# A two-layer vision tower on one core: the last layer's opening reordered, table loads and filler products moved

## The chip, the cores and the metric

The kernel runs on one core of a Trainium2 chip. The metric is the device time of one execution in microseconds (us). Three executions of the kernel before took 309.43, 309.87 and 310.24 us; their median, 309.87 us, is the time that the change is compared with. A separate execution was taken with the profiler on, and all rows below come from that one.

## The reference

Sixteen images of 3x96x96 are cut into 36 patches each, projected to 192 features, and a class token is put in front: 37 tokens an image, 592 tokens in all. Then come two layers, each an attention and a feed-forward part with a residual:

```python
h = tok(x); h = concatenate([cls_tok, h])
h = h + L0_attn(layernorm(h))     # 12 heads, rotary tables, full softmax over the 37 tokens
h = h + L0_ffn(layernorm(h))      # 4 experts, exact gelu, the best expert of each token
h = h + L1_attn(layernorm(h))     # 12 heads, window of 6 tokens to each side
h = h + L1_ffn(layernorm(h))      # 16 experts, top 4 of each token, and its own inner residual
```

The last part is the one that the change is mostly about. With `y = layernorm(h)` it is

```python
t = y * rsqrt(mean(y * y) + EPS) * scale
g = t @ gate_w.T + gate_b
vals, idx = top_k(g, 4); w = softmax(vals) / 4
hid = t @ w1 + b1                       # 16 experts, a "glu" half and a "linear" half of 192
hid = min(glu, 7) * sigmoid(1.702 * glu) * (clip(linear, -7, 7) + 1)
out = y + 4 * sum over experts of w * (hid @ w2 + b2)
```

## The kernel before, in words

Each engine has its own program, in one order fixed in the source; engines meet only at counting semaphores. `x_hi`, `x_lo` and `x_rest` hold the normalized tokens transposed to features-by-tokens, each number split into a rounded part and a rest, so that a product over all 192 features takes five TensorE passes (`features`). A pass over half of the tokens (296 columns) is the unit of work on TensorE; five of them make a half of a unit.

`stay_busy(n)` (line 619) issues n products whose result nobody reads, on a constant tile `one`; each is two matmuls in the trace. `turn_rows(stage)` begins with `BUSY[stage]` of them and then transposes the five row tiles of a normalized `n`, each when VectorE has written it. Stage 0 precedes the first attention, 1 the first feed-forward part, 2 the second attention, 3 the last part.

`norm(stage)` on VectorE makes the normalized rows: rows of tiles 0 to 4 in turn (`row(t)`, line 1297), where the last waits for a power on GpSimd (`power`, line 473). `feature_hi(stage)` on ScalarE copies the four transposed pieces out of PSUM into `x_hi` and `x_rest`; `feature_lo(stage)` on VectorE subtracts the rounded parts to make `x_lo` and the lower part of `x_rest` (line 1255 is the helper for all such two-input operations). TensorE's first product of a stage waits for the first `x_lo` piece.

`load_table(f)` (line 1057) is an activation of one column, put where ScalarE is to fetch the table of function `f` ahead of its use. There are four functions with a table of their own: exp in the attentions and in the last gates, gelu in the first feed-forward part, and `Gelu_apprx_sigmoid` in the last. Copies and identities run under any of them.

The second attention on ScalarE (`attention(1)`, line 1065) copies two of the features three times over (`three_times`), loads the exp table, and makes 16 scaled copies of the keys (line 1079); TensorE's first scores wait for eight of these (`keys_act`), for GpSimd's keys (`kb_b`, line 487) and for VectorE's queries.

The last part. TensorE takes expert pairs as three units of 128 hidden features, each with a glu part (0) and a linear part (1), and each part in two halves of tokens (`up1_unit`, line 965). Between the two glu halves of unit 0 it turns the gate scores (`turn_scores`), from which VectorE finds the gates (`find_gates`, line 1663): the eight greatest of each row, the picks, the marks (`match_replace`), the differences to the greatest (`gap_ready`), the exponential on ScalarE (line 1178), product, sum, reciprocal, product (`gate_ready`). TensorE transposes the gates (`turn_gates`, line 930) after unit 1, ScalarE copies them out (`turned_gates`), VectorE makes their rest (`gates_lo`), and four products (`broadcast_gate`, line 948) spread the gates of pair 0 over all partitions, one bank for all four, each copied out by `keep_gate` before the next. The other pairs' gates come through DRAM. ScalarE's own order there is: score rows, five passes that make the residual `y` from `h` (line 1164, the reference's `y + ...`), `linear(0)`, the exponential, the table load, `swish(0)`, `turned_gates`, `linear(1)`, `swish(1)`, then gate copies between `swish` and `linear` of units 2 and 3; from unit 4 on a regular loop of `swish(unit)`, `hidden_hi(unit - 2)`, `linear(unit)`. PSUM banks of the up products are reused in the order of `UP_BANK`, so that a half of a unit can begin only when ScalarE or VectorE has read an earlier one (`free_up_bank`, line 956).

SyncE issues the loads in an order of its own, GpSimd issues the rounded copies of weights and computes their rests; no line of either is touched by the change. GpSimd's last additions (line 608) wait for the five residual passes.

Of the kernel before, what the change touches and what calls it, by code (L numbers as in the profile page):

```python
# [24 lines left out]
P = 128  # L25
# [25 lines left out]
EXPERTS1 = 16  # L51
TOP = 4
# [87 lines left out]
def vit_tower(nc, x, w_embed, start, early, late, mult, att0, att1, ffn0, ffn1, v_dram, out):  # L140
    ctx = ExitStack()
    with ctx:
# [472 lines left out]
        def _(pe):  # L615
# [332 lines left out]
            def broadcast_gate(expert, hf):  # L948

                if expert or hf:  # L950
# [3 lines left out]
                   True, True).then_inc(bc_done, 1)  # L954

            def free_up_bank(unit, part, hf):

                fill = 4 * unit + 2 * part + hf
                earlier = [f for f in range(fill) if UP_BANK[f] == UP_BANK[fill]]
                if earlier:  # L960
                    unit, at = divmod(earlier[-1], 4)
                    read = lin_read if at >= 2 else glu_ready if unit < 2 else act1_ready
                    pe.wait_ge(read, 2 * unit + at % 2 + 1)
# [26 lines left out]
            for unit in range(UNITS * PAIRS):  # L990
                p, u = divmod(unit, UNITS)
                if u == 0:
                    pe.wait_ge(up1_lo, p + 1)
                up1_unit(unit, 0, glu_done, (lambda: turn_scores(1, EXPERTS1, gate1_done)) if unit == 0 else None)

                if unit == 2:
                    pe.wait_ge(gt_lo, 2)
                    broadcast_gate(0, 0)
                elif unit == UNITS:
                    broadcast_gate(1, 1)  # L1000
                between = (lambda: broadcast_gate(0, 1)) if unit == 2 else None
                up1_unit(unit, 1, lin_done, between)
                if unit == 1:
                    turn_gates()
                elif unit == 2:
                    broadcast_gate(1, 0)
                elif unit == UNITS:
                    pe.wait_ge(bc_ready, 4)
                    pe.wait_ge(gt_rows, 2)
                    pe.wait_ge(act1_ready, 2 * UNITS)  # L1010
                    open_sums(0)
                    open_sums(1)
# [38 lines left out]
        def _(act):  # L1051
# [13 lines left out]
            def attention(layer):  # L1065
                s = A[layer]
                if layer == 0:
                    load_table(ACT.Exp)
                act.wait_ge(x_lo_ready, 4 * (2 * layer + 1))
                for k in range(layer, 3):  # L1070
                    copy(*three_times(k)).then_inc(s["x_thrice"], 1)
                if layer:
                    load_table(ACT.Exp)
                for hf in range(2):
# [63 lines left out]
            act.wait_ge(blank_ready, 9)  # L1138
            act.wait_ge(early_in, 16)
            feature_hi(0)  # L1140
            attention(0)
            feature_hi(1)
            load_table(ACT.Gelu)
            keep_rows(0, EXPERTS0)
            act.wait_ge(late_in, 16)
            for u in range(EXPERTS0 * CHUNKS0):
                if u >= 2:
                    act.wait_ge(hid0_lo_ready, u - 1)
                for hf in range(2):
                    act.wait_ge(up0_done, 2 * u + hf + 1)  # L1150
                    act.activation(hid0[:, u % 2, hf * HALF:(hf + 1) * HALF], up0_bank(u, hf), ACT.Gelu,  # L1151
                                   bias=cl[:, LATE_AT["b1"][0] + u:LATE_AT["b1"][0] + u + 1]).then_inc(hid0_ready, 1)
            feature_hi(2)
            attention(1)
# [6 lines left out]
            keep_rows(1, EXPERTS1)  # L1161
            act.wait_ge(shift_ready, 2)
            for t in range(TILES):
                act.activation(h[:, t, :], h[:, t, :], ACT.Identity, bias=shift[:, t:t + 1], scale=spread2[:, t:t + 1]).then_inc(y_ready, 1)
            act.wait_ge(lin_b1_ready, 1)
# [9 lines left out]

            linear(0)
            act.wait_ge(gap_ready, 1)
            act.activation(gate[:], gate[:], ACT.Exp).then_inc(exp_ready, 1)
            load_table(ACT.Gelu_apprx_sigmoid)

# [26 lines left out]
            def hidden_hi(unit):  # L1207
# [4 lines left out]
                copy(hid1_hi[:, slot, :], hid1[:, unit % 2, :]).then_inc(hid1_hi_ready, 1)  # L1212

            swish(0)
            turned_gates()
# [12 lines left out]
            for unit in range(UNITS + 1, UNITS * PAIRS):  # L1228
                swish(unit)
                hidden_hi(unit - 2)  # L1230
                linear(unit)
            for k in range(3):
                if k < 2:
# [17 lines left out]
        def _(dve):  # L1251
# [275 lines left out]

            def first_ones(layer, scores, picks, left, count, ready, ready_at):

# [3 lines left out]
                dve.wait_ge(top_ready, TILES * (layer + 1))  # L1533
                dve.tensor_copy(picks[:, :, 0:count], top8[:, :, 0:count]).then_inc(pick_ready, 1)
                dve.wait_ge(pick_ready, layer + 1)
                for t in range(TILES):
# [119 lines left out]
            def first_glu(unit):  # L1656

                for hf in range(2):
                    dve.wait_ge(glu_done, 2 * unit + hf + 1)
                    dve.tensor_scalar(glu[:, unit, hf * HALF:(hf + 1) * HALF], up_bank(unit, 0, hf), b1[:, unit:unit + 1], LIMIT,  # L1660
                                      add, ALU.min).then_inc(glu_ready, 1)

            def find_gates():

                dve.wait_ge(gate1_done, 1)
                shifted(ps[:, 7, :], EXPERTS1, s1, cut(cl, LATE_AT, "gate1_b"), s1_ready)
                first_ones(1, s1, pick1, s1_left, TOP, s1_ready, 2)
                tt(among[:], s1_left[:, :, 0:EXPERTS1], s1[:, :, 0:EXPERTS1], ALU.not_equal).then_inc(among_ready, 1)
                tt(gate[:], s1[:, :, 0:EXPERTS1], top8[:, :, 0:1].broadcast_to([P, TILES, EXPERTS1]), sub).then_inc(gap_ready, 1)
                first_glu(0)  # L1670
                dve.wait_ge(exp_ready, 1)
# [104 lines left out]
BUSY_AT_START = 6  # L1776
BUSY = [16, 5, 9, 8]
BUSY_BEFORE_OUTPUTS = 4
# [128 lines left out]
```

## Time and profile before

| | us |
|---|---|
| median of three runs (lowest, highest) | 309.87 (309.43, 310.24) |
| the profiled execution's own time | 309.24 |
| its span, first to last instruction | 307.4 |
| TensorE busy (share of the span) | 295.0 (96%) |
| VectorE busy | 235.2 (77%) |
| ScalarE busy | 151.4 (49%) |
| GpSimd busy | 120.7 (39%) |

The granted TensorE clock is 1.00 over the whole span. The two times differ by 1.84 us, which lies outside the first and last instruction. A busy TensorE is not one that does useful work: the filler products count as busy, 112 matmuls and 21.9 us in all. In the timelines a row gives the start, the duration, engine, line, operation, output and input, shapes and count; in brackets stands how long the engine sat idle before and what released it. Rows of several instructions are merged, and consecutive instructions overlap a little in their pipelines.

### The profile page before, as it was taken

The numbers are of one execution on the slowest core, as the hardware profiler recorded it, in microseconds if no ns is written. First come the engines' busy times: TensorE is split into PE (matmuls) and PEld (weight loads), VectorE is DVE, ScalarE is ACT, GpSimd is POOL, SyncE is SP. The second block draws the span as 40 slices with busy tenths as digits, with TensorE's granted clock in tenths as the row PEclk, the third lists the DMA queues.
The fourth block names the chain that finished last, engine by engine and source line by source line (L and its number), as shares of the span: only waits on it lengthen the run. The fifth ranks groups of instructions, "written<-read, shape, count | busy, mean of one in ns | idle before, by whom it ended". The sixth has DMA issues, their size and how long they took to land.

```text
span 307.4 us, 5927 instructions
## 1 busy us (share of the span) xinstructions
PE 295.0 (96%) x2299; PEld 275.7 (90%) x2299; DVE 235.2 (77%) x495; ACT 151.4 (49%) x305; POOL 120.7 (39%) x138
## 2 busy tenths in 40 slices
PE   7989999999999999999989999997999999999995
PEld 7988988886999999998878789887999999999994
DVE  3678966786979698898954568777979798796775
ACT  5628932417333333420891241687655555665561
POOL 5062296633500656102249421300556537451012
PEclk9999999999999999999999999999999999999999
DMA  7999336203006252004042500007797976935002
GB/s 252 418 367 328 99 121 241 93 0 104 0 2 249 111 177 106 2 0 143 2 141 92 192 3 2 1 0 222 227 299 212 277 251 181 318 105 161 0 2 59
DMA packets 12267, 42.76 MB, mean 139 GB/s; under 512 B 1392, under 2 KB 2112, under 8 KB 11600
## 3 DMA queue, kind: packets, MB, share of 16 engines
q1 hardware_dynamic: 8608, 27.37, 26.4%
q0 software_dynamic: 3536, 14.95, 14.6%
q8 instruction: 18, 0.29, 0.4%
q14 instruction: 9, 0.07, 0.1%
q10 hardware_dynamic: 96, 0.06, 0.1%
HBM read 41.89 MB, written 0.49 MB: 138 GB/s over the span
## 4 chain that ended last, share of the span: by engine, by line
PE 81%; DVE 10%; ACT 3%; issue 2%; DMA 1%; POOL 1%; SPq 0%; DVEq 0%; ACTq 0%
PE ps L617 77%; DVE hid_lo L1255 2%; PE ps L750 2%; DMA px_raw<-in_x 1%; PE ps L781 1%; DVE hn L1297 1%; DVE stats L1267 1%; DVE hn L1255 1%; DVE hid L1255 1%; ACT gate_bc L1053 1%; POOL rstd L473 1%; DVE hn L1631 1%; DVE prod L1692 1%; POOL factor L467 1%; ACT lin L1173 1%
## 5 line engine op out<-in xcount | busy, mean ns | idle before, releaser
L496 POOL TENSOR_TENSOR f<-f_raw,f 128x386 fp32r<-128x386 f32 (+2 forms) x76 | 75.1, 1017 | 80.3 <-DMA f<-in_ffn 43.7
L617 PE MATMUL ps<-x_hi,f 128*128 128x296 f32 x288 | 64.3, 304 | 1.0 <-ACT act L1204 1.0
L617 PE MATMUL ps<-x_rest,f 128*128 128x296 f32 x288 | 62.5, 298 | 0.0
L617 PE MATMUL ps<-f,hid_hi 128*128 128x384 f32 (+1 forms) x270 | 55.4, 325 | 0.8 <-DVE hid_lo L1255 0.4
L1255 DVE TENSOR_TENSOR hid_lo<-hid,hid_hi 128x592 fp32r<-128x592 f32 (+1 forms) x49 | 44.1, 903 | 12.6 <-ACT hid_hi L1053 11.8
L617 PEld LDWEIGHTS ps<-x_hi,f 128*128 128x128 f32 x288 | 45.9, 189 | 1.8 <-ACT act L1204 1.3
L617 PEld LDWEIGHTS ps<-x_rest,f 128*128 128x128 f32 x288 | 46.7, 188 | 0.0
L617 PEld LDWEIGHTS ps<-f,hid_hi 128*128 128x128 f32 x270 | 42.4, 181 | 1.3 <-DVE hid_lo L1255 0.7
L1151 ACT ACTIVATE hid<-ps,cl 128x296 f32<-128x296 f32 x48 | 24.3, 508 | 39.2 <-PE ps L617 32.3
L617 PE MATMUL ps<-x_lo,f 128*128 128x296 f32 x144 | 43.0, 299 | 0.0
L1204 ACT ACTIVATE act<-ps,cl 128x296 f32<-128x296 f32 x44 | 22.1, 508 | 35.9 <-PE ps L617 35.6
L617 PE MATMUL ps<-f,hid_lo 128*128 128x192 f32 (+1 forms) x240 | 39.0, 264 | 0.2 <-DVE hid_lo L1255 0.2
L617 PEld LDWEIGHTS ps<-f,hid_lo 128*128 128x128 f32 (+1 forms) x240 | 34.1, 182 | 1.3 <-issue 0.4
L617 PEld LDWEIGHTS ps<-x_lo,f 128*128 128x128 f32 x144 | 27.1, 188 | 0.0
L1692 DVE SCALAR_TENSOR_TENSOR prod<-act,lin 128x592 f32<-128x592 f32 (+1 forms) x25 | 22.3, 894 | 2.9 <-DVE lin L1697 0.5
L1255 DVE TENSOR_TENSOR hid<-prod,gate_bc 128x592 f32<-128x592 f32 (+1 forms) x25 | 20.8, 837 | 2.8 <-ACT gate_bc L1053 1.9
L617 PE MATMUL ps<-one 128*128 128x192 f32 x112 | 21.9, 347 | 0.9 <-POOL one L536 0.9
L1173 ACT ACTIVATE lin<-ps,lin_b 128x296 f32<-128x296 f32 x48 | 21.6, 502 | 0.2
L1092 ACT ACTIVATE probs<-probs 111x444 f32<-111x444 f32 (+1 forms) x12 | 6.9, 574 | 28.1 <-DVE probs L1255 28.1
L617 PEld LDWEIGHTS ps<-one 128*128 128x128 f32 x112 | 19.7, 203 | 1.1 <-POOL one L536 0.9
L1556 DVE CAST hid_hi<-hid 128x592 fp32r<-128x592 f32 x24 | 14.0, 585 | 7.7 <-ACT hid L1151 7.5
L1431 DVE TENSOR_REDUCE o_max<-ps 111x12 f32<-111x444 f32 (+1 forms) x12 | 7.4, 618 | 14.9 <-PE ps L617 14.9
(172 smaller groups left out, 525.2 us busy)
## 6 DMA issues: line engine op xcount, KB each, us to landing
f_raw<-in_ffn SPq DMA_DIRECT2D x8, 769.0 KB, 4.2
f<-in_ffn POOLq DMA_DIRECT2D x8, 769.0 KB, 4.8
f_raw<-in_ffn SPq DMA_DIRECT2D x4, 1344.0 KB, 6.1
f<-in_ffn POOLq DMA_DIRECT2D x4, 1344.0 KB, 7.5
gate_bc<-values_by_rows SPq DMA_DIRECT2D x14, 296.0 KB, 5.3
f_raw<-in_ffn SPq DMA_DIRECT2D x8, 288.0 KB, 6.0
f<-in_ffn POOLq DMA_DIRECT2D x8, 288.0 KB, 4.9
gate_bc<-values_by_rows SPq DMA_DIRECT2D x14, 148.0 KB, 6.3
```

Of the source, the lines that this page charges most:

```text
L467: pool.tensor_tensor(factor[:, lo:hi], spread2[:, lo:hi], minus_half[:, lo:hi], ALU.pow).then_inc(factor_ready, 1)
L496: last = pool.tensor_tensor(lo[:, at:to], raw[:, at:to], hi[:, at:to].bitcast(F32), ALU.subtract)
L617: return pe.matmul(o, lhs, rhs, start=start, stop=stop, skip_group_check=True)
L750: last = pe.transpose(ps[0:STACK, 5 + g % 2, r * STACK:r * STACK + m], probs[0:m, g % 2, r * TRIO:(r + 1) * TRIO, :].rearrange("p h k -> p ...
L1092: act.activation(probs[0:m, g % 2], probs[0:m, g % 2], ACT.Exp, scale=SCALE).then_inc(s["p_ready"], 1)
L1151: act.activation(hid0[:, u % 2, hf * HALF:(hf + 1) * HALF], up0_bank(u, hf), ACT.Gelu, bias=cl[:, LATE_AT["b1"][0] + u:LATE_AT["b1"][0] + ...
L1173: act.activation(lin[:, unit % 2, hf * HALF:(hf + 1) * HALF], up_bank(unit, 1, hf), ACT.Identity, bias=lin_b1[:, at:at + 1]).then_inc(lin_ ...
L1204: act.activation(act1[:, unit % 2, hf * HALF:(hf + 1) * HALF], up_bank(unit, 0, hf), ACT.Gelu_apprx_sigmoid, bias=cl[:, at:at + 1]).then_i ...
L1255: return dve.tensor_tensor(o, a, b, op)
L1431: dve.tensor_reduce(o_max[0:m, g % 2, :], sc, AX_X, ALU.max).then_inc(s["max_ready"], 1)
L1556: dve.tensor_copy(hid0_hi[:, u % 4, :], hid0[:, u % 2, :]).then_inc(hid0_hi_ready, 1)
L1692: return dve.scalar_tensor_tensor(out=o, in0=gelu, scalar=GELU_AT_LIMIT, in1=linear, op0=ALU.min, op1=mult)
```

## The change

Six edits, in source order. The longer context is left out.

```diff
+            def first_broadcast():
+                pe.wait_ge(gt_lo, 2)
+                broadcast_gate(0, 0)
...
-                up1_unit(unit, 0, glu_done, (lambda: turn_scores(1, EXPERTS1, gate1_done)) if unit == 0 else None)
+                up1_unit(unit, 0, glu_done, (lambda: turn_scores(1, EXPERTS1, gate1_done), None, first_broadcast)[unit] if unit < 3 else None)
+
+                if unit == UNITS:
+                    broadcast_gate(1, 1)
+                between = {1: turn_gates, 2: lambda: broadcast_gate(0, 1)}.get(unit)
+                up1_unit(unit, 1, lin_done, between)
                 if unit == 2:
-                    pe.wait_ge(gt_lo, 2)
-                    broadcast_gate(0, 0)
-                elif unit == UNITS:
-                    broadcast_gate(1, 1)
-                between = (lambda: broadcast_gate(0, 1)) if unit == 2 else None
-                up1_unit(unit, 1, lin_done, between)
-                if unit == 1:
-                    turn_gates()
-                elif unit == 2:
                     broadcast_gate(1, 0)
...
             def attention(layer):
-                if layer == 0:
-                    load_table(ACT.Exp)
...
-                if layer:
-                    load_table(ACT.Exp)
...
+            load_table(ACT.Exp)
             feature_hi(0)
             attention(0)
+            load_table(ACT.Gelu)
             feature_hi(1)
-            load_table(ACT.Gelu)
             keep_rows(0, EXPERTS0)
...
+            load_table(ACT.Exp)
             feature_hi(2)
             attention(1)
...
             keep_rows(1, EXPERTS1)
-            act.wait_ge(shift_ready, 2)
-            for t in range(TILES):
-                act.activation(h[:, t, :], h[:, t, :], ACT.Identity, bias=shift[:, t:t + 1], scale=spread2[:, t:t + 1]).then_inc(y_ready, 1)
+            act.wait_ge(gap_ready, 1)
+            act.activation(gate[:], gate[:], ACT.Exp).then_inc(exp_ready, 1)
+            load_table(ACT.Gelu_apprx_sigmoid)
             act.wait_ge(lin_b1_ready, 1)
...
-            linear(0)
-            act.wait_ge(gap_ready, 1)
-            act.activation(gate[:], gate[:], ACT.Exp).then_inc(exp_ready, 1)
-            load_table(ACT.Gelu_apprx_sigmoid)
+            def normed_rows(t):
+                act.wait_ge(shift_ready, 2)
+                act.activation(h[:, t, :], h[:, t, :], ACT.Identity, bias=shift[:, t:t + 1], scale=spread2[:, t:t + 1]).then_inc(y_ready, 1)
...
+            linear(0)
             swish(0)
             turned_gates()
             linear(1)
...
                 linear(unit)
+                if unit <= UNITS + TILES:
+                    normed_rows(unit - UNITS - 1)
...
+            def gaps():
+                tt(gate[:], s1[:, :, 0:EXPERTS1], top8[:, :, 0:1].broadcast_to([P, TILES, EXPERTS1]), sub).then_inc(gap_ready, 1)
+                first_glu(0)
+
             def find_gates():
...
-                first_ones(1, s1, pick1, s1_left, TOP, s1_ready, 2)
+                first_ones(1, s1, pick1, s1_left, TOP, s1_ready, 2, gaps)
                 tt(among[:], s1_left[:, :, 0:EXPERTS1], s1[:, :, 0:EXPERTS1], ALU.not_equal).then_inc(among_ready, 1)
-                tt(gate[:], s1[:, :, 0:EXPERTS1], top8[:, :, 0:1].broadcast_to([P, TILES, EXPERTS1]), sub).then_inc(gap_ready, 1)
-                first_glu(0)
                 dve.wait_ge(exp_ready, 1)
...
-BUSY = [16, 5, 9, 8]
+BUSY = [9, 5, 9, 8]
```

In words. In the last part TensorE turns the gates between the two linear halves of unit 1 instead of after them, and makes the first gate broadcast between the two glu halves of unit 2 instead of after them. VectorE computes the differences and the first glu (`gaps`, called inside `first_ones` right after the picks) ahead of the marks. ScalarE does the exponential and the load of the `Gelu_apprx_sigmoid` table first, then `linear(0)`; the five residual passes go into the regular loop, one after `linear` of units 4 to 8. Elsewhere the exp table is asked for before stage 0's and stage 2's features, the gelu table before stage 1's, and stage 0 begins with 9 filler products in place of 16.

## Rows read from the trace of the kernel before

**Rows 1.** The page: the chain that ended last, shares by engine.
```profile
PE 81%; DVE 10%; ACT 3%; issue 2%; DMA 1%; POOL 1%; SPq 0%; DVEq 0%; ACTq 0%
```
**Rows 2.** Timeline of TensorE (PE), 14 to 30 us.
```profile
15.63 5.45 PE L617 MATMUL ps<-one 128*128 128x192 f32 x32
20.91 0.27 PE L641 MATMUL ps<-ce,hn 128*128 128x128 f32 x1
...
22.93 0.51 PE L617 MATMUL ps<-x_hi,a 128*128 128x296 f32 x2 [0.84 <-ACT x_hi L1053]
```
**Rows 3.** Timeline of VectorE (DVE), 14 to 30 us.
```profile
18.30 0.67 DVE L1297 TENSOR_SCALAR hn<-hn,moments,rstd 128x192 f32<-128x192 f32 x2
...
22.27 0.56 DVE L1255 TENSOR_TENSOR x_lo<-ps,x_hi 128x384 fp32r<-128x384 f32 x1 [1.67 <-ACT x_hi L1053]
```
**Rows 4.** Timeline of VectorE, 63 to 86 us (stage 1).
```profile
68.48 0.67 DVE L1297 TENSOR_SCALAR hn<-hn,moments,rstd 128x192 f32<-128x192 f32 x2
...
70.68 0.55 DVE L1255 TENSOR_TENSOR x_lo<-ps,x_hi 128x384 fp32r<-128x384 f32 x1
```
**Rows 5.** Timeline of TensorE, 63 to 86 us (stage 1).
```profile
68.92 0.33 PE L641 MATMUL ps<-ce,hn 128*128 128x128 f32 x1 [0.49 <-DVE hn L1297]
...
74.05 0.43 PE L617 MATMUL ps<-x_rest,f 128*128 128x296 f32 x2
```
**Rows 6.** Busy us by stretch: PE, PEld, DVE, ACT, POOL, then clock, DMA share, GB/s.
```profile
22.93:27.50 4.57, 4.57 (x30) 4.14 (x30) 3.78 (x6) 3.47 (x5) 2.17 (x3) 1.00 0.78 264
144.60:147.10 2.50, 1.88 (x11) 0.90 (x11) 2.02 (x9) 1.06 (x3) 0.95 (x2) 1.00 0.49 193
203.76:211.87 8.11, 6.07 (x39) 5.10 (x37) 5.31 (x10) 7.75 (x20) 0.61 (x1) 1.00 0.35 99
```
**Rows 7.** Waits by releaser: us in total, times, longest us.
```profile
ACT x_hi L1053 <- PE ps L641: 16.4, 6, 8.5
```
**Rows 8.** Timeline of ScalarE (ACT), 60 to 80 us.
```profile
73.90 1.12 ACT L1151 ACTIVATE hid<-ps,cl 128x296 f32<-128x296 f32 x2
```
**Rows 9.** Timeline of ScalarE, 134 to 172 us (stage 2).
```profile
151.73 1.28 ACT L1057 ACT_TABLE_LOAD   x1
...
153.13 7.03 ACT L1079 ACTIVATE kb_a<-k_a,ce 128x296 f32<-128x296 f32 x16
```
**Rows 10.** Timeline of TensorE, 134 to 172 us.
```profile
156.80 0.42 PE L617 MATMUL ps<-cm_hi 37*111 37x444 f32 x1 [0.89 <-issue]
```
**Rows 11.** Timeline of ScalarE, 184 to 216 us (the last part opens).
```profile
197.27 2.29 ACT L1164 ACTIVATE hn<-hn,shift,spread 128x192 f32<-128x192 f32 x5
...
200.94 1.28 ACT L1057 ACT_TABLE_LOAD   x1
...
203.76 0.70 ACT L1053 ACTIVATE gate_t<-ps 16x512 fp32r<-16x512 f32 x2 [0.74 <-PE ps L935]
204.37 0.87 ACT L1173 ACTIVATE lin<-ps,lin_b 128x296 f32<-128x296 f32 x2
205.15 0.68 ACT L1197 ACTIVATE act<-glu 128x592 f32<-128x592 f32 x1
```
**Rows 12.** Timeline of VectorE, 184 to 216 us.
```profile
198.89 0.17 DVE L1534 COPY pick<-top 128x20 f32<-128x20 f32 x1
...
201.90 0.24 DVE L1255 TENSOR_TENSOR gate<-gate,gate_sum 128x80 f32<-128x80 f32 x1
```
**Rows 13.** Timeline of TensorE, 184 to 216 us.
```profile
202.32 0.44 PE L617 MATMUL ps<-x_hi,f 128*128 128x296 f32 x2
...
203.00 0.67 PE L935 MATMUL ps<-ce,gate 128*16 128x128 f32 x5
...
208.24 0.40 PE L617 MATMUL ps<-gate_t,cm_hi 128*128 128x296 f32 x1 [0.68 <-ACT gate_bc L1053]
...
211.87 0.54 PE L617 MATMUL ps<-x_hi,f 128*128 128x296 f32 x2 [1.04 <-ACT act L1204]
```
**Rows 14.** Timeline of ScalarE, 210 to 240 us (the regular loop).
```profile
220.15 0.51 ACT L1204 ACTIVATE act<-ps,cl 128x296 f32<-128x296 f32 x1 [1.56 <-PE ps L617]
```

More of the change, by code:

```diff
@@ L1526, in shifted, with first_ones @@
                        bias[0:m].unsqueeze(1).broadcast_to([m, hi - lo, experts]), add).then_inc(sem_, 1)
-            def first_ones(layer, scores, picks, left, count, ready, ready_at):
+            def first_ones(layer, scores, picks, left, count, ready, ready_at, meanwhile=None):
                 dve.wait_ge(ready, ready_at)
@@ L1534, in first_ones @@
                 dve.tensor_copy(picks[:, :, 0:count], top8[:, :, 0:count]).then_inc(pick_ready, 1)
+                if meanwhile:
+                    meanwhile()
                 dve.wait_ge(pick_ready, layer + 1)
```

## The prediction

> **What bounds the kernel now.** I read the page first: its table of engines, then the chain that ended last [rows 1]. TensorE holds 81% of that chain, so only time in which TensorE stands still, or works for nothing, can be won, and the question at each edit is what TensorE is waiting for there. VectorE's 10% and ScalarE's 3% say that such places exist: the openings of the stages. Next I read the timelines of the engines around each edited line, looking for the bracket of idle time in a TensorE row and the row of the engine named in it. Three places show one. At 22.93 us TensorE starts the first attention after 0.84 idle and, before that, 5.45 us of filler [rows 2]. At 156.80 it starts the second attention's scores after 0.89 idle [rows 10]. Between 203.76 and 211.87 it is busy for 6.07 of 8.11 us while ScalarE is busy for 7.75 [rows 6]: here ScalarE sets the pace.
>
> **Part 1: 9 filler products in place of 16.** The 16 products are 32 matmuls from 15.63 to 20.91, (20.91 - 15.63) / 32 = 0.165 us each [rows 2]. The first transpose comes at 20.91, though VectorE had begun its tile at 18.30 [rows 3]: the filler itself holds the transposes back. Nine products take 18 x 0.165 = 2.97 us and end at 18.60. What is late next is VectorE. Stage 1 shows the same steps with a short filler, so I lay it over stage 0: there the first transpose comes 68.92 - 68.48 = 0.44 after the first row's start [rows 4, 5], here at 18.74, so nine products end 0.14 before they would be in the way. There the first `x_lo` piece ends at 70.68 + 0.55 = 71.23, which is 2.75 after the first row's start [rows 4]; here at 21.05. Before it ended at 22.27 + 0.56 = 22.83 [rows 3]. So TensorE's start at 22.93 [rows 2] moves 1.78 us ahead. Everything after it in the first attention waits for products, copies and each other, not for a load or a clock time, and the shift carries through. Bounds: 0, if another chain holds the opening as long; above, 2.31, the seven products' own 14 x 0.165. I take 1.78, since stage 1 shows each step of it.
>
> **Part 2: gelu table before stage 1's features.** The load goes into idle time: ScalarE waits for transposes 16.4 us in six places, the longest 8.5 [rows 7], and one load with its one-column activation takes 153.13 - 151.73 = 1.40 [rows 9]. The score rows come sooner, but what VectorE needs, the first hidden unit, hangs on TensorE: its second half of products ends at about 74.05 + 0.43 = 74.48 [rows 5], and two passes of 1.12 us from 73.90 [rows 8] end 0.54 after that, about one pass. Nothing comes sooner; I take 0. Bounds: 0 to 0.1, and below nothing if the load should not fit into the wait, up to 1.40 lost.
>
> **Part 3: exp table before stage 0's and stage 2's features.** In stage 2 the load stands between the copies and the 16 key passes, 151.73 to 153.13 [rows 9]. Each key pass takes 7.03 / 16 = 0.44, so the eighth ends at about 156.65, and TensorE's scores start at 156.80 [rows 10]: the wait is for these. Without the load the eighth ends 1.40 sooner, at 155.25, but TensorE is with its value products until 156.80 - 0.89 = 155.91. So 0.89 is won and 0.51 stays unused. What is late next is TensorE itself. The moved load lies in the wait for stage 2's transposes, the 8.5 us [rows 7]; without that cover it would cost its 1.40. The keys of GpSimd and the queries of VectorE are read by the same scores; if one of them is the last arrival, less is won, down to 0. I take 0.89. In stage 0 the trace shows no load of its own, only the one-column activation, moved ahead into another wait: 0.
>
> **Part 4: the opening of the last part.** ScalarE's stretch from 203.76 on is nearly solid [rows 6], so it shifts as a whole with its first instruction, the copy of the turned gates, which waited 0.74 for the transposes [rows 11]. TensorE turned the gates at 203.00; between the linear halves of unit 1 it can do so at 202.32 [rows 13], 0.68 sooner. Three things must be there by then.
>
> The gates: VectorE had them at 201.90 + 0.24 = 202.14 [rows 12]. The new order has the same instructions, with glu and differences ahead of the marks, so the end stays at about 202.15, 0.17 ahead.
>
> ScalarE: the differences start when the picks end, 198.89 + 0.17 = 199.06, and take about 0.24 like the last product of the same 80 columns [rows 12]: 199.30. The exponential of 80 columns I bound by a residual pass of 192, 2.29 / 5 = 0.46 [rows 11]; then table and activation 1.40 [rows 9], `linear(0)` 0.87 like `linear(1)`, `swish(0)` 0.68 like `swish(1)` [rows 11]: 202.71. The turned gates come at 202.32 + 0.76 (203.76 - 203.00) = 203.08. ScalarE is there with 0.37 to spare. Behind its new wait for the differences stand the table, `linear(0)` and `swish(0)`; `linear(0)` frees the banks of unit 1's last half and unit 2's first, which TensorE wants only after the turned gates, and it ends at about 202.0.
>
> The broadcasts: VectorE's rest of the gates comes 0.68 sooner as well; the first broadcast still waits for it, with half of unit 2's glu products now behind it instead of ahead. That half is used by `swish(2)`, which comes later than both. What is late next is ScalarE again, with its gate copies: the waits before 208.24 and 211.87 [rows 13] remain, shifted. I take 0.68. Bounds: 0, if gates or ScalarE come later than worked out; 0.8, if the earlier glu also ends a short wait for a bank in unit 1.
>
> The residual passes do not count as won: ScalarE does them at 197.27 to 199.56 [rows 11], when it would now wait for the differences until 199.30. In the loop each costs 0.46 per unit, and there ScalarE waits 1.56 for TensorE in every unit [rows 14], so they are hidden; without that cover five cost 2.29. Their late readers, GpSimd's and VectorE's last additions, come some 60 us after. No step of the change issues or passes a load.
>
> The load of the table is the dearest item of that slack. The Trainium skill (ScalarE: Activation LUTs, "What ACT_TABLE_LOAD costs") puts a switch at about 2.66 us, the load and a drain. Rows 9 and 11 show the load alone, and the next work 1.40 after its start; by the page's price ScalarE would be 0.89 late for the turned gates, and the gain of this part would turn into a loss of 0.21.
>
> **Sum.** 1.78 + 0 + 0.89 + 0.68 = 3.35 us. The profiled execution took 309.24, so it would take 305.89 (its span 307.4 - 3.35 = 304.05 and the 1.84 outside). The median of the runs shown is 0.63 above that execution; the forecast for the median is 309.87 - 3.35 = 306.52, say 306.5.
>
> **Rivals.** *The clock falls.* The engine that did filler until 20.91 now has only ten transposes between 18.60 and 21.15. If the granted clock falls from 2.4 to 1.2 GHz there, the opening of the attention, 4.57 us busy for 4.57 at clock 1.00 [rows 6], doubles: 4.57 lost against 3.35 won, 1.22 slower than before, 311.1. It decides from 3.35 us of full-clock work done at the lower level. Against it: before stage 2, which has nine products already, TensorE is busy for 1.88 of 2.50 us, transposes and little else, and the clock stays at 1.00 [rows 6]. The Trainium skill (TensorE: Matmul & The Clock Gate, "Part 1: The HAM clock gate") calls the throttled state the default that activity lifts; this rule speaks against taking filler away, and the row of stage 2 is where the trace shows no fall. Chance 0.05.
>
> *The last part gives nothing*: the gates or ScalarE come later than the turned place wants, 0.17 and 0.37 being thin, and the half unit is lost again to a wait: 1.78 + 0.89 won, 307.2. For it: the margins; against it: the rows give both as met. 0.15, of which 0.02 is a longer hold by the table load (from 1.40 + 0.37 + 0.68 = 2.45 us on nothing is left).
>
> *The opening is held by another chain*: something at a fixed time, such as GpSimd's work after 20.6 us, slows VectorE or takes the shorter filler's place. Only 0.89 + 0.68 won, 308.3. Against it: stage 1's steps. 0.07.
>
> *The scores wait for other keys*: part 3 gives nothing: 1.78 + 0.68, 307.4. Against it: the releaser fits the eighth key pass to 0.15 us. 0.05.
>
> **How the numbers follow.** My forecast, all three gains, has 0.68. Its own range is 305.9 to 307.1, for the spread of the runs shown and the 0.1 of some terms. The range for 8 in 10 reaches to the cases without one gain and leaves out the clock and half of the case at 308.3: 305.7 to 308.0. A measurement of this kernel can tell about 0.3%, 0.93 us, from no change: faster means below 308.94. The forecast and the last three rivals lie there, 0.95; of these I take 0.04 off to no change for two of them coming together. Faster 0.91, same 0.04, slower 0.05.
>
> **What would show it.** Part 1 right: the first transposes near 18.75, the first attention product near 21.15, clock 1.00 there. Part 3 right: no idle time ahead of the first scores, and the load within the wait before stage 2's features. Part 4 right: the turned gates' copy some 0.7 us sooner after stage 3's transposes than before, and the same two waits in TensorE after it. Parts 1 and 3 fall if TensorE's idle time only moves a row further down; the whole falls if the clock in the stretch after 21 us is below 1.00.

## The result, and the profile after

The changed kernel takes 306.31 us (median of 5 runs, 305.80 to 306.32). The kernel before, run beside it, takes 309.61 (5 runs, 309.43 to 310.24). The ratio is 0.988, with a 95% interval of 0.9865 to 0.9896. It is faster by 3.30 us, the difference of the medians; the forecast was 3.35 less, and 306.5. In the experiments below a single execution is now and then some us longer than the rest of its kernel (310.27 in one set of eight whose others end at 306.68), which widens an interval.

The profiled execution took 306.32 us, its span 304.5, at a clock of 1.00 throughout. The page of the kernel after, its first part and its chain of waits:

```profile
PE 293.4 (96%) x2285; PEld 273.1 (90%) x2285; DVE 235.3 (77%) x495; ACT 151.5 (50%) x305; POOL 122.7 (40%) x138
...
PE 81%; DVE 10%; ACT 3%; POOL 2%; DMA 1%; issue 1%; SPq 0%; DVEq 0%; ACTq 0%; POOLq 0%
```

The chain is still TensorE's, in nearly the same shares as in [rows 1]: what went were pieces of idle time and filler on one chain, no bound was replaced. To see where, cut both traces at the same seven instructions of TensorE and compare the stretches between them. In us, each number being the difference of two starts in a timeline:

```
                                                      before    after   difference
first filler product -> first attention product         7.30     5.54     -1.76
first attention product -> filler of stage 2          118.43   118.30     -0.13
filler of stage 2 -> first scores of attention 2       15.44    14.49     -0.95
first scores -> first product on x_rest, stage 3       38.87    38.92     +0.05
that product -> first opening sums (gate_t, cm_hi)     16.99    16.28     -0.71
opening sums -> last products                          90.09    90.09      0.00
```

That is 3.50 us less. The spans differ by only 2.9, because in this execution the filler starts at 16.20 and not at 15.63: TensorE waits longer for the patch rows ahead of it. The view of waits by releaser (us in total, times, longest) of the kernel after shows it:

```profile
PE ps L617 <- ACT px_hi L1052: 1.4, 2, 1.1
```

Before, that wait took 0.9 in all. The change doesn't touch these loads, and in the seven experiments below that have a filler it starts anywhere between 15.41 and 15.94. VectorE begins its first normalized rows later by as much, at 18.87 against 18.30 [rows 3]. So I put the 0.57 down to the loads of this execution; the other four executions, with spans of 303.9 to 304.4, have no trace that would show it. What the change did stands in the rows of the table.

**Opening of the first attention.** Timeline of TensorE (start, us, engine, line, operation), kernel after, against [rows 2]:

```profile
16.20 3.15 PE L617 MATMUL ps<-one 128*128 128x192 f32 x18
19.40 0.30 PE L641 MATMUL ps<-ce,hn 128*128 128x128 f32 x1
...
21.23 0.29 PE L641 MATMUL ps<-ce,hn 80*128 80x80 f32 x1 [0.39 <-DVE hn L1296]
...
21.74 0.51 PE L617 MATMUL ps<-x_hi,a 128*128 128x296 f32 x2
```

The transposes now follow the filler after 3.20 us, and the bracket ahead of the first attention product is gone. The one bracket left is 0.39 before the last transpose, for VectorE's last rows. The chain of waits of the kernel after, cut to this stretch (start, us, what), goes through VectorE and GpSimd; before, it ran through TensorE's products without a break from 7.46 to 21.08, the filler among them:

```profile
18.87 0.67 DVE hn L1296 x2
...
20.14 0.63 POOL rstd L473
...
20.79 0.39 DVE hn L1296
```

**Second attention.** Timelines of ScalarE and of TensorE, kernel after, against [rows 9, 10]:

```profile
135.97 1.28 ACT L1056 ACT_TABLE_LOAD   x1
...
144.46 0.49 ACT L1052 ACTIVATE x_hi<-ps 128x384 fp32r<-128x384 f32 x1 [6.99 <-PE ps L641]
...
150.31 7.03 ACT L1074 ACTIVATE kb_a<-k_a,ce 128x296 f32<-128x296 f32 x16
```
```profile
154.24 0.36 PE L617 MATMUL ps<-a,thrice_rest 128*111 128x192 f32 x2
154.53 0.45 PE L617 MATMUL ps<-cm_hi 37*111 37x444 f32 x1
```

The load lies wholly in the wait for the transposes, of which 6.99 are left. The scores follow the value products with no bracket.

**Opening of the last part.** Timelines of ScalarE, VectorE and TensorE, kernel after, against [rows 11 to 13]:

```profile
197.03 0.27 ACT L1160 ACTIVATE gate<-gate 128x80 f32<-128x80 f32 x1 [1.89 <-DVE gate L1254]
197.32 1.28 ACT L1056 ACT_TABLE_LOAD   x1
...
198.72 0.89 ACT L1170 ACTIVATE lin<-ps,lin_b 128x296 f32<-128x296 f32 x2
199.50 0.69 ACT L1193 ACTIVATE act<-glu 128x592 f32<-128x592 f32 x1
200.84 0.70 ACT L1052 ACTIVATE gate_t<-ps 16x512 fp32r<-16x512 f32 x2 [0.64 <-PE ps L935]
```
```profile
196.76 0.23 DVE L1254 TENSOR_TENSOR gate<-s,top 128x80 f32<-128x80 f32 x1
196.91 0.95 DVE L1661 TENSOR_SCALAR glu<-ps,cl 128x296 f32<-128x296 f32 x2
...
199.76 0.24 DVE L1254 TENSOR_TENSOR gate<-gate,gate_sum 128x80 f32<-128x80 f32 x1
```
```profile
199.62 0.43 PE L617 MATMUL ps<-x_rest,f 128*128 128x296 f32 x2
200.06 0.68 PE L935 MATMUL ps<-ce,gate 128*16 128x128 f32 x5
...
205.31 0.40 PE L617 MATMUL ps<-gate_t,cm_hi 128*128 128x296 f32 x1 [0.41 <-ACT gate_bc L1052]
...
208.95 0.54 PE L617 MATMUL ps<-x_hi,f 128*128 128x296 f32 x2 [1.04 <-ACT act L1200]
```

The gates are turned 200.06 - 193.45 = 6.61 us after the first product on `x_rest`; before it was 203.00 - 195.67 = 7.33. From there to the opening sums both take the same, 209.73 - 200.06 = 9.67 and 212.66 - 203.00 = 9.66. So the whole 0.7 is the place of the transposes, and behind it ScalarE sets the pace as before. Busy time by stretch, kernel after (us; PE, PEld, DVE, ACT, POOL; clock, DMA share, GB/s), against [rows 6]:

```profile
21.74:26.31 4.57, 4.57 (x30) 4.13 (x30) 3.78 (x6) 3.63 (x5) 3.96 (x4) 1.00 0.74 274
200.84:208.95 8.11, 6.47 (x45) 5.74 (x43) 5.35 (x11) 7.76 (x20) 0.61 (x1) 1.00 0.32 101
```

### The profile page after: what moved, and what is told of

Read it like the earlier page. It is cut to its first block, busy times and chain, and to the rows that moved or that the text cites. A ratio compares the mean times of both kernels' runs of the same rounds, so it can differ in the third digit from the quotient of the medians.

```text
span 304.5 us, 5899 instructions
## 1 busy us (share of the span) xinstructions
PE 293.4 (96%) x2285; PEld 273.1 (90%) x2285; DVE 235.3 (77%) x495; ACT 151.5 (50%) x305; POOL 122.7 (40%) x138
## 4 chain that ended last, share of the span: by engine, by line
PE 81%; DVE 10%; ACT 3%; POOL 2%; DMA 1%; issue 1%; SPq 0%; DVEq 0%; ACTq 0%; POOLq 0%
PE ps L617 78%; PE ps L750 2%; DMA w_raw<-in_w_embed 1%; DVE hn L1296 1%; DVE stats L1266 1%; DVE hid_lo L1254 1%; PE ps L781 1%; DVE hn L1254 1%; POOL rstd L473 1%; DVE hid L1254 1%; ACT gate_bc L1052 1%; DVE hn L1632 1%; DVE prod L1695 1%; POOL factor L467 1%; DVE hid_hi L1557 0%
## 5 line engine op out<-in xcount | busy, mean ns | idle before, releaser
L496 POOL TENSOR_TENSOR f<-f_raw,f 128x386 fp32r<-128x386 f32 (+2 forms) x76 | 77.6, 1049 | 78.2 <-DMA f<-in_ffn 53.3
L1254 DVE TENSOR_TENSOR hid<-prod,gate_bc 128x592 f32<-128x592 f32 (+1 forms) x25 | 22.7, 911 | 3.1 <-ACT gate_bc L1052 1.9
L1557 DVE CAST hid_hi<-hid 128x592 fp32r<-128x592 f32 x24 | 14.9, 619 | 8.3 <-ACT hid L1147 8.2
L617 PE MATMUL ps<-one 128*128 128x192 f32 x98 | 19.5, 349 | 0.9 <-POOL one L536 0.9
L617 PE MATMUL ps<-kb_a,qz_a 128*111 128x296 f32 (+1 forms) x64 | 18.6, 424 | 0.0
L617 PEld LDWEIGHTS ps<-one 128*128 128x128 f32 x98 | 17.3, 205 | 1.1 <-POOL one L536 0.9
```

The source lines that it names most:

```text
L496: last = pool.tensor_tensor(lo[:, at:to], raw[:, at:to], hi[:, at:to].bitcast(F32), ALU.subtract)
L617: return pe.matmul(o, lhs, rhs, start=start, stop=stop, skip_group_check=True)
L1254: return dve.tensor_tensor(o, a, b, op)
L1557: dve.tensor_copy(hid0_hi[:, u % 4, :], hid0[:, u % 2, :]).then_inc(hid0_hi_ready, 1)
```

## The experiments

All are timed against the kernel before on the same chip, with its median at 309.49 for the first four and at 309.61 for the last four. The question of the first four was which edit carries which term; of the next two, whether the filler's rival and the free term were real; the last two attack the wait that the change left. The two medians of the kernel before differ by 0.12, so differences of medians between the first four and the changed kernel are good to no better than that.

**The filler alone undone.** The changed kernel with

```
-BUSY = [9, 5, 9, 8]
+BUSY = [16, 5, 9, 8]
```

> The changed kernel with 16 filler products at stage 0 again, all else kept. Theory (the filler held the transposes back, and what is won there is carried to the end): 1.76 us slower than the changed kernel, which took 7.30 - 5.54 = 1.76 less from the first filler to the first attention product; so about 308.1 where the changed kernel takes 306.3. Rival (the opening's gain is given back to a later wait, and the rest comes from elsewhere): no slower than 306.6. In the trace: the first transpose about 5.3 us after the first filler, not 3.2.

Measured: 307.71 us (307.47 to 309.35), ratio 0.9952 (0.9936 to 0.9967). Timeline of TensorE in this kernel:

```profile
15.65 5.45 PE L617 MATMUL ps<-one 128*128 128x192 f32 x32
20.93 0.27 PE L641 MATMUL ps<-ce,hn 128*128 128x128 f32 x1
...
22.86 0.51 PE L617 MATMUL ps<-x_hi,a 128*128 128x296 f32 x2 [0.75 <-ACT x_hi L1052]
```

The long filler and the idle time behind it are back, and the stretch takes 7.21 in place of 5.54: 1.67. By the medians it is 1.40, or 1.52 with each kernel set against the kernel before beside it. The stretch is still 0.09 shorter than in the kernel before: ScalarE's first copy of the transposed rows starts 6.03 after the filler's start (21.68 - 15.65) and not 6.12 (21.75 - 15.63). Why isn't shown; the moved one-column activation did not stand in its way, since in the kernel before it comes at 22.95, behind all four copies. So 1.67 of the 1.76 belongs to the filler.

**The exp load put back between the copies and the key passes of stage 2.**

```
+                if layer:
+                    load_table(ACT.Exp)
...
-            load_table(ACT.Exp)
             feature_hi(2)
```

> The changed kernel with the second attention's exp table asked for after the copies again. Theory (the scores wait for the eighth key pass, and the load stands ahead of it): idle time of about 0.9 us before TensorE's first scores returns, 0.9 to 1.0 us slower than the changed kernel, about 307.3. Rival (other keys or queries, or later waits, hold the scores about as long): less than 0.3 us slower.

Measured: 307.16 us (306.66 to 307.98), ratio 0.9928 (0.9916 to 0.994). Timelines of ScalarE and TensorE in this kernel:

```profile
150.27 1.28 ACT L1056 ACT_TABLE_LOAD   x1
...
151.68 7.03 ACT L1076 ACTIVATE kb_a<-k_a,ce 128x296 f32<-128x296 f32 x16
```
```profile
155.34 0.42 PE L617 MATMUL ps<-cm_hi 37*111 37x444 f32 x1 [0.89 <-issue]
```

The 0.89 is back, and the stretch takes 15.45 against 14.49, 0.96 more. The 0.07 between the two is how a bracket is counted: it begins at the modelled end of the product before, and in the changed kernel the scores start 154.24 + 0.36 - 154.53 = 0.07 ahead of that end.

**TensorE's order alone undone:** the gates turned after unit 1, the first broadcast after unit 2's glu halves; ScalarE's and VectorE's new order kept.

```
-                between = {1: turn_gates, 2: lambda: broadcast_gate(0, 1)}.get(unit)
+                between = (lambda: broadcast_gate(0, 1)) if unit == 2 else None
                 up1_unit(unit, 1, lin_done, between)
-                if unit == 2:
+                if unit == 1:
+                    turn_gates()
...
```

> The changed kernel with TensorE's gate transposes after unit 1 and its first broadcast after unit 2's glu halves again; ScalarE's and VectorE's new orders kept. Theory (TensorE's place for the transposes sets when ScalarE's chain of gate copies starts): 0.6 to 0.7 us slower than the changed kernel, about 307.0. Rival (ScalarE's new order, exponential and table first, carries the gain of the last part): no slower, within 0.2 us.

Measured: 306.80 us (306.54 to 306.96), ratio 0.9913 (0.99 to 0.9926). Timeline of TensorE in this kernel, and of the kernel before one row of the waits by releaser, that of TensorE's weight loads (PEld):

```profile
200.63 0.67 PE L935 MATMUL ps<-ce,gate 128*16 128x128 f32 x5
```
```profile
PEld ps L617 <- DVE glu L1660: 0.2, 1, 0.2
```

From the first product on `x_rest` to the opening sums it takes 16.79, against 16.28 in the changed kernel and 16.99 in the one before. The four other experiments that keep all edits of the last part as they are (16 or 0 filler products, either table load put back) take 16.27 or 16.28, so differences of a few hundredths can be read here. The expectation missed by a little: 0.51 is lost, not the 0.6 to 0.7 named. The new orders of ScalarE and VectorE are worth the other 0.20 by themselves here. It lies ahead of the turn: the gates are turned 200.63 - 193.50 = 7.13 after the first product on `x_rest`, where the kernel before took 7.33. What has gone is the wait of TensorE in unit 1 for a bank that VectorE's first glu reads, the 0.2 in the row above, which stands neither in this kernel nor in the changed one: the new order of VectorE does that glu sooner.

**The other way round:** the kernel before with TensorE's new order, 9 filler products and the moved table loads, but ScalarE's and VectorE's last part as before.

```
+                between = {1: turn_gates, 2: lambda: broadcast_gate(0, 1)}.get(unit)
...
-BUSY = [16, 5, 9, 8]
+BUSY = [9, 5, 9, 8]
```

> The kernel before with TensorE's new order, the 9 filler products and the moved table loads, but ScalarE's and VectorE's order in the last part as before: residual passes first, linear(0), then exponential and table load; differences and glu after the marks. Theory (TensorE's place alone carries it; in the old order ScalarE is through with swish(0) at 203.02 of its own clock and the turned gates would come at 203.08): within 0.2 us of the changed kernel, about 306.4. Rival (without ScalarE's new order it is late for the turned gates): 0.4 to 0.7 us slower than the changed kernel.

Measured: 306.35 us (306.14 to 310.27, 8 runs), ratio 0.9909 (0.9875 to 0.9942); the stretch takes 16.31, 0.03 more than with everything. The interval is wide, so the reading goes by the median and the stretch. ScalarE's timeline in this kernel:

```profile
195.12 2.29 ACT L1161 ACTIVATE hn<-hn,shift,spread 128x192 f32<-128x192 f32 x5
197.48 1.13 ACT L1170 ACTIVATE lin<-ps,lin_b 128x296 f32<-128x296 f32 x2
198.51 0.26 ACT L1175 ACTIVATE gate<-gate 128x80 f32<-128x80 f32 x1
198.79 1.28 ACT L1056 ACT_TABLE_LOAD   x1
...
200.19 0.68 ACT L1194 ACTIVATE act<-glu 128x592 f32<-128x592 f32 x1
200.93 0.71 ACT L1052 ACTIVATE gate_t<-ps 16x512 fp32r<-16x512 f32 x2
```

With five residual passes and `linear(0)` ahead of the exponential, ScalarE is through with `swish(0)` at 200.87, and the turned gates come at 200.93. It has 0.06 to spare where the changed kernel has 0.64. So TensorE's place for the gates carries Part 4: alone it is worth 16.99 - 16.31 = 0.68. The new orders of ScalarE and VectorE are worth 0.03 on top of it but 0.20 without it, so the gains do not add. Here TensorE still waits 0.2 for the bank, and comes to the turn when the gates are there; in the changed kernel it comes sooner and waits for the gates.

**No filler at all,** for the rival of the clock: `BUSY = [0, 5, 9, 8]`.

> The changed kernel with no filler product at stage 0 (9 become 0). TensorE then idles about 3 us after the patch products and does only ten transposes until the first attention product. Theory (VectorE's rows set the transposes; filler at this place gives nothing but the clock, and the clock stays): the attention product comes 5.4 to 5.6 us after the last patch product as in the changed kernel, the time within 0.3 us of it, clock 1.00. Rival (the clock falls to its lower level without filler): granted clock well below 1.00 between about 19 and 26 us, the opening products take up to twice as long, 1 to 4.6 us slower than the changed kernel.

Measured: 307.29 us (306.06 to 307.57), ratio 0.9916 (0.9902 to 0.9931). Timeline of TensorE and busy time by stretch in this kernel:

```profile
15.61 0.25 PE L617 MATMUL ps<-w_split,px_lo 128*80 128x192 f32 x1
19.19 0.45 PE L641 MATMUL ps<-ce,hn 128*128 128x128 f32 x1 [3.33 <-DVE hn L1296]
...
21.71 0.83 PE L617 MATMUL ps<-x_hi,a 128*128 128x296 f32 x2 [0.17 <-issue]
```
```profile
15.86:19.19 3.33, 0.01 (x1) 0.03 (x1) 3.17 (x16) 0.95 (x2) 1.54 (x3) 0.92 1.01 344
19.19:21.71 2.52, 2.35 (x10) 1.63 (x11) 1.95 (x8) 1.12 (x4) 1.47 (x3) 0.50 0.98 388
21.71:25.53 3.82, 3.82 (x16) 3.82 (x16) 2.11 (x5) 2.80 (x4) 3.77 (x4) 0.51 0.69 279
25.53:28.93 3.40, 3.40 (x27) 3.40 (x27) 3.33 (x4) 3.23 (x4) 0.00 (x0) 1.00 1.01 345
```

The expectation's theory missed and its rival came true. TensorE stands still for 3.33 us, and then the granted clock is 0.50, its level of 1.2 GHz, through the ten transposes and the first three groups of attention products, and 1.00 again from 25.53 on. From the last patch product to the first attention product it takes 6.10 (15.61 to 21.71), in the changed kernel 5.63 (16.11 to 21.74). Not all of the 0.47 is the clock. VectorE's timeline in this kernel:

```profile
18.67 0.67 DVE L1296 TENSOR_SCALAR hn<-hn,moments,rstd 128x192 f32<-128x192 f32 x2
```

Its first normalized rows begin 3.06 after the last patch product, in the changed kernel 2.76 (16.11 to 18.87), because an operation on the attention's weights, late by a load, held VectorE until 15.46. From these rows to the first attention product it is 3.04 here and 2.87 there: 0.17 for slow transposes. The three groups take 3.82; in the changed kernel the same three take 24.14 - 21.74 = 2.40. Of these 1.42, between 0.9 and 1.2 is still there at stage 2's filler (119.51 against 118.3 to 118.6 in the other kernels). By the medians it loses 1.32 to the next kernel below, which differs from the changed one by nothing measurable; its six executions spread from 306.06 to 307.57, and the one in the trace is the longest. So the rival's mechanism is real: the clock was down when the transposes began, after TensorE had stood still. Nine products are enough to keep it off. The Trainium skill (TensorE: Matmul & The Clock Gate, "Part 1: The HAM clock gate") has the low level as the one that the chip falls back to when TensorE is not busy; the trace agrees, with 0.50 after 3.33 us of nothing.

**The gelu load put back behind stage 1's features.**

```
-            load_table(ACT.Gelu)
             feature_hi(1)
+            load_table(ACT.Gelu)
```

> The changed kernel with the gelu table asked for after stage 1's features again. Theory (TensorE's second half of the first hidden unit comes later than ScalarE in either order): within 0.15 us of the changed kernel, 306.3. Rival (the load holds up the score rows and the first hidden unit): 0.3 to 1.4 us slower.

Measured: 305.97 us (305.86 to 306.31), ratio 0.9886 (0.9873 to 0.9899), which is not told apart from the changed kernel's 0.988. Timelines of ScalarE, first the changed kernel, then this one:

```profile
63.01 1.28 ACT L1056 ACT_TABLE_LOAD   x1
...
68.83 0.49 ACT L1052 ACTIVATE x_hi<-ps 128x384 fp32r<-128x384 f32 x1 [4.33 <-PE ps L641]
...
72.71 1.12 ACT L1147 ACTIVATE hid<-ps,cl 128x296 f32<-128x296 f32 x2 [0.34 <-PE ps L617]
```
```profile
68.28 0.49 ACT L1052 ACTIVATE x_hi<-ps 128x384 fp32r<-128x384 f32 x1 [5.84 <-PE ps L641]
...
69.99 1.28 ACT L1056 ACT_TABLE_LOAD   x1
...
72.16 1.12 ACT L1147 ACTIVATE hid<-ps,cl 128x296 f32<-128x296 f32 x2
```

The first hidden unit starts 3.88 us after the features in both (72.71 - 68.83, 72.16 - 68.28): with the load moved ahead ScalarE waits 0.34 for TensorE there, with the load behind the features that time goes to the load. Part 2 is worth nothing, as forecast.

**ScalarE's small gate copies given to VectorE.** TensorE's last wait of the opening, 1.04, hangs on ScalarE, busy for 7.76 of 8.11 us. Four of its copies there fill the mixed gate plane from 64 partitions. VectorE can make them, one per expert, from the plane beside it:

```
...
-                copy(gate_bc[:, expert, cols], ps[:, 7, 0:HALF])
-                copy(gate_bc[mix, 2, cols], ps[mix, 7, 0:HALF]).then_inc(bc_ready, 1)
+                copy(gate_bc[:, expert, cols], ps[:, 7, 0:HALF]).then_inc(bc_ready, 1)
...
+            def keep_mix(expert):
+                dve.wait_ge(bc_ready, 2 * expert + 2)
+                mix = slice(expert * REST, (expert + 1) * REST)
+                dve.tensor_copy(gate_bc[mix, 2, :], gate_bc[mix, expert, :]).then_inc(mix_ready, 1)
...
```

> The changed kernel, with the four copies of half a bank (64 partitions) that keep_gate makes for the third unit taken off ScalarE; VectorE makes them from the copy in SBUF, one of 592 columns an expert, after it has multiplied units 0 and 1. Theory (from the turned gates to the products of unit 3, ScalarE's chain sets the pace, and four copies of about 0.3 us each in it cost as much): TensorE's last wait there ends 1.0 to 1.3 us sooner, time 305.1 to 305.3. Rival (VectorE's products or the gates' rest come next and hold it): less than 0.4 us faster.

Measured: 305.03 us (305.00 to 305.31), ratio 0.9856 (0.9843 to 0.9869); the interval ends below that of the kernel measured beside it that equals the changed one (0.9873 to 0.9899). TensorE's timeline in this kernel:

```profile
204.72 0.40 PE L618 MATMUL ps<-gate_t,cm_hi 128*128 128x296 f32 x1
...
207.52 0.55 PE L618 MATMUL ps<-x_hi,f 128*128 128x296 f32 x2 [0.23 <-ACT act L1200]
```

The wait of 0.41 is gone, that of 1.04 is down to 0.23, and the stretch to the opening sums takes 15.16, 1.12 less. ScalarE did set the pace there.

**The same, with the second half of the first glu behind the marks,** so that the gates come before TensorE wants them:

```
...
+                first_glu(0, [0])
...
+                first_glu(0, [1])
                 dve.wait_ge(exp_ready, 1)
...
```

> As e7_mix_on_dve, and the second half of the first glu goes after the marks instead of before them, where VectorE waits for its own result. In the changed kernel the gates were ready about 0.15 us after TensorE could have turned them. Theory: the turned gates 0.1 us sooner, so 0.1 us faster than e7_mix_on_dve. Rival (another wait in the same chain, such as the exponential's, takes its place): no different from it.

Measured: 304.96 us (304.65 to 305.39), ratio 0.9853 (0.984 to 0.9865), the lowest median here. Timeline of TensorE in this kernel:

```profile
199.60 0.67 PE L936 MATMUL ps<-ce,gate 128*16 128x128 f32 x5
```

The stretch takes 14.97, 0.19 less than the one above, because the gates are turned 199.60 - 193.17 = 6.43 us after the first product on `x_rest` and not 6.61. The times alone don't tell the two apart.

## Why the prediction was right

*Part 1, 1.78 forecast, 1.76 in the traces.* The step held: the filler itself was what the transposes waited for, and VectorE's rows come next. The overlay of stage 1 put the first attention product at 21.15 for a filler from 15.63; the kernel with the gelu load put back starts its filler at 15.65 and that product at 21.18. The forecast's own term, the filler, is worth 1.67 by the kernel with 16 products. The other 0.09 is ScalarE's sooner copy, which the step didn't count and whose cause is open, so the 0.02 between 1.78 and 1.76 is in part luck. That nine products are not too few rested on the look at stage 2; the run without filler shows that this was the right thing to ask.

*Part 2, 0 forecast.* The traces differ by 0.13 there, but over all kernels with a filler that stretch varies between 118.30 and 118.57 without a cause in the change, and undoing the edit moves nothing.

*Part 3, 0.89 forecast, 0.95 measured.* Right in its mechanism: the eighth key pass was what the scores waited for, and TensorE itself is next. The bracket of a row is a little less than what is won, by the overlap of two products. In stage 0 the one-column activation now lies in ScalarE's wait for the transposes (17.01) and costs nothing, as forecast. (The kernel has three functions with a table of their own, exp, gelu and `Gelu_apprx_sigmoid`, not four.)

*Part 4, 0.68 forecast, 0.71 measured.* The place and the size of the step hold: TensorE's place alone gives 0.68. That the whole part gives so nearly the same is luck, for two of its three margins were off and cancelled. Set in the forecast's own frame (the first product on `x_rest` is 195.67 - 193.45 = 2.22 sooner), the gates were due at 199.93 and came at 200.00; TensorE was due at 200.10 and would have been ready at about 199.89, by an estimate: its last pair of products starts at 199.62, and in the last run, where it waits for nothing, the turn follows such a pair by 0.27. It is sooner since the earlier glu also ends unit 1's short wait for a bank, the case named for the upper bound. So TensorE waited 0.17 for the gates, where the forecast had the gates 0.17 ahead; the last run takes that wait away and wins 0.19. This is also why ScalarE's and VectorE's orders add only 0.03: of the 0.20 that the bank gives, the gates take 0.17 back. ScalarE had 0.64 to spare and not 0.37: the exponential takes 0.27, where a residual pass of 0.46 was taken for it, and starts a little sooner. The 0.64 also shows that the earlier load of the table was more cover than need, for without it 0.06 remained. In the loop ScalarE's wait for TensorE goes from 1.56 [rows 14] to 1.12 in the units with a residual pass, and the last stretch takes 90.09 both times: hidden, as forecast.

*The rivals.* The clock stays at 1.00 with nine products. The last part gives all that was asked of it, and the table's load holds ScalarE for 198.72 - 197.32 = 1.40. In all three loads above that work follows at once, it is 1.40, 1.41 and 1.40 from the load's start to that work. The Trainium skill (ScalarE: Activation LUTs, "What ACT_TABLE_LOAD costs") puts a switch at about 2.66, a load and a drain; no drain shows here, and the measurement decides. No chain at a fixed time holds the opening of the first attention: VectorE's rows and GpSimd's `rstd` come next, as in the overlay, and end in time for a product at about 21.15. The scores of the second attention wait for no other keys.

*The sum.* The four terms came to 3.35 and the traces give 3.55 for them (0.13 of it noise), the medians 3.30. The forecast time of 306.5 stood on a median before of 309.87, from three executions; with five it is 309.61, so the agreement to 0.2 in the time itself is no closer a test than that in the difference.

## What to carry to other kernels

Filler has a right length: it should end when the first real operand is there, since what outlasts it delays work, though not one for one: with a filler from 15.65 the first transposes came 2.08 later here (20.93 against 18.85), the first attention product 1.68 later. Taking it all away cost 1.3 us by the medians, most of it in clock. Before an edit is credited, undo it alone and also do it alone: the new orders of ScalarE and VectorE are worth 0.20 alone and 0.03 on top of TensorE's, because another wait, that for the gates, then comes last. Where a stretch has one engine busy for 7.76 of 8.11 us, moving its start wins only what the start moves; taking four small copies off it won 1.12 more.

## What the runs showed of the hardware that was not expected

The half clock cost less than its stretch suggests. Ten transposes and three groups of products ran at 0.50, 2.40 us of full-clock products became 3.82, and at stage 2 some 1.0 of the 1.42 lost was left; the prediction's rival had a loss of 4.57. The start of TensorE's filler moved between 15.41 and 16.20 us over nine profiled executions of kernels that load the same patches, as much as a term of the sum, so terms are best read from stretches inside a trace and not from spans. And the stretch should begin at what the work waits for. In the execution with the earliest filler (15.41) the first attention product came at 21.23 all the same, 5.82 later and not 5.54: VectorE began its first rows at 18.37, and TensorE stood 0.35 ahead of the first transpose. From VectorE's first rows to that product it is 2.86 or 2.87 in every kernel with nine products.
